# GpSimd's share of the low parts of P waits for VectorE's last low part instead of the first chunk's cast

**Profiler page.** One profiled execution on the slowest core, in us unless ns is written; L12 is line 12 of the kernel. 1 busy time (PEld: TensorE's weight loads), 2 busy tenths in 40 slices (PEclk: granted clock), 3 DMA queues, 4 the chain that ended last, 5 costly groups with the idle time before them and its releaser, 6 DMA issues.

```text
span 438.9 us, 11248 instructions
## 1 busy us (share of the span) xinstructions
PE 393.9 (90%) x4535; PEld 298.5 (68%) x4535; DVE 316.8 (72%) x843; ACT 253.2 (58%) x399; POOL 205.5 (47%) x173
## 2 busy tenths in 40 slices
PE   1889999577988999998999998999998979789992
PEld 1847677346877887687787686888586866557671
DVE  7787777529999977299878499877589887554321
ACT  5802555065876786477887477778386760235450
POOL 5474255247445453254353266655157560341556
PEclk9999999898999999999999999999999998989997
DMA  8943742136000000000000000000000010116621
GB/s 251 374 188 96 216 125 77 33 98 219 3 1 1 2 4 1 1 25 3 1 2 4 1 25 14 9 8 2 1 25 9 15 38 1 36 45 190 185 91 38
DMA packets 26252, 27.03 MB, mean 62 GB/s; under 512 B 2768, under 2 KB 21663, under 8 KB 25928
## 3 DMA queue, kind: packets, MB, share of 16 engines
q1 hardware_dynamic: 23766, 22.02, 16.0%
q0 software_dynamic: 2304, 4.25, 3.0%
q10 hardware_dynamic: 130, 0.04, 0.0%
HBM read 18.30 MB, written 9.58 MB: 64 GB/s over the span
## 4 chain that ended last, share of the span: by engine, by line
PE 65%; DVE 21%; issue 8%; ACT 2%; POOL 2%; DMA 1%; POOLq 0%; DVEq 0%; ACTq 0%
PE sc L869 8%; DVE Pl L1376 8%; DVE Ph L1371 7%; PE sc L715 7%; PE pj L724 6%; PE pj L839 6%; PE tT L918 5%; PE cx L901 4%; PE cx L903 3%; PE cx L902 3%; PE pj L849 3%; PE tT L655 3%; PE pj L869 2%; PE pj L918 2%; PE sc L648 2%
## 5 line engine op out<-in xcount | busy, mean ns | idle before, releaser
L869 PE MATMUL sc<-Tq,Tk 64*128 64x128 f32 (+2 forms) x640 | 78.6, 345 | 0.0
L901 PE MATMUL cx<-Vh,Ph 128*128 128x65 f16 x630 | 65.7, 197 | 12.3 <-DVE Pl L1376 7.9
L901 PEld LDWEIGHTS cx<-Vh,Ph 128*128 128x128 f16 x630 | 58.3, 98 | 18.5 <-POOL Vl L414 7.6
L869 PEld LDWEIGHTS sc<-Tq,Tk 64*128 64x128 f32 x640 | 62.3, 187 | 11.6
L902 PE MATMUL cx<-Vl,Ph 128*128 128x64 f16 x630 | 65.5, 195 | 0.0
L903 PE MATMUL cx<-Vh,Pl 128*128 128x65 f16 x630 | 65.2, 195 | 0.0
L1371 DVE CAST Ph<-Pf 128x1024 f16<-128x1024 f32 (+1 forms) x48 | 49.6, 1036 | 14.6 <-ACT Pf L591 14.4
L902 PEld LDWEIGHTS cx<-Vl,Ph 128*128 128x128 f16 x630 | 58.7, 100 | 0.5 <-issue 0.3
L903 PEld LDWEIGHTS cx<-Vh,Pl 128*128 128x128 f16 x630 | 58.8, 99 | 0.0
L504 ACT ACTIVATE hT<-sc,RT 128x320 f32<-128x320 f32 x64 | 33.7, 527 | 30.6 <-PE sc L715 30.0
L1371 DVE CAST Ph<-Wf 128x1024 f16<-128x1024 f32 (+1 forms) x48 | 43.9, 915 | 6.6 <-ACT Wf L591 6.6
(11 more groups left out here) (247 smaller groups left out, 991.5 us busy)
## 6 DMA issues: line engine op xcount, KB each, us to landing
W<-in_L_ffn_w SPq DMA_DIRECT2D x32, 256.0 KB, 3.1
disp<-empty SPq DMA_DIRECT2D x2, 1320.0 KB, 7.7
XE<-disp SPq DMA_DIRECT2D x18, 132.0 KB, 2.4
X<-xmid SPq DMA_DIRECT2D x4, 256.0 KB, 3.5
out<-X SPq DMA_DIRECT2D x4, 256.0 KB, 2.3
XR<-disp SPq DMA_DIRECT2D x18, 33.0 KB, 2.2
X<-in_L_attn_states SPq DMA_DIRECT2D x2, 256.0 KB, 3.3
X<-in_L_attn_states SPq DMA_DIRECT2D x1, 512.0 KB, 4.9
```

The lines of the kernel that those rows point to most:

```text
L869: m = mm(score_bank(h, c)[:, o + x:o + y], Tk[u][half(h), q:q + P], Tq[u][half(h), q + x:q + y], start=False, stop=last and (c, h) != (2, 0))
L901: mm(bank[:, o:o + HD + 1], Ph[u][:, h, a:a + P], Vh[u][:, kt, h, :], start=kt == 0, stop=False)
```

**Old kernel.**

| | before |
|---|---|
| median of 3 runs | 440.94 us (439.9 to 441.31) |
| the profiled execution, its own time | 440.64 us |
| its span in the trace | 438.9 us |
| PE busy | 393.9 us (90%) |
| DVE busy | 316.8 us (72%) |
| ACT busy | 253.2 us (58%) |
| POOL busy | 205.5 us (47%) |
| PE's context product, idle before it | 12.3 us, 7.9 of it until DVE's `Pl` |
| POOL `Pl`, 32 instructions | 69.8 us, 2.18 each |

**Computes.**

```python
x = x + 0.5 * _L0_ffn_ref(_layernorm(x), gate_w, w1, b1, w2, b2)      # 8 experts, capacity 320, DFF 512
x = x + _L0_attn_ref(_layernorm(x), Wq, bq, Wk, bk, Wv, bv, Wo, bo)   # 4 sequences of 512, 16 heads of 64
x = x + 0.5 * _L0_ffn_ref(_layernorm(x), gate_w, w1, b1, w2, b2)

# in _L0_attn_ref
q, k, v = (proj(Wq, bq), proj(Wk, bk), proj(Wv, bv))                  # proj: tanh(states @ W + bias)
alpha = jnp.einsum('bhqd,bhkd->bhqk', q, k) / jnp.sqrt(jnp.float32(d))
alpha = jnp.where(causal, alpha, jnp.finfo(jnp.float32).min)
alpha = jax.nn.softmax(alpha, axis=-1)
ctx = jnp.einsum('bhqk,bhkd->bhqd', alpha, v)
return jnp.tanh(ctx @ Wo + bo)
```

**Patch.** GpSimd's subtraction for chunk 0 of pair `s` waits for both of VectorE's low parts of that pair (chunks 1 and 2) in place of the cast of chunk 0. Nothing else differs.

```diff
             def p_low(s, u):
-                pool.wait_ge(S["p_hi"], 3 * s + 1)
+                pool.wait_ge(S["p_lo_v"], 2 * s + 2)
                 low(Pl[u][:, :, 0:GN], Pf[u][:, :, 0:GN], Ph[u][:, :, 0:GN], S["p_lo_p"])
```

**Estimate beforehand.** TensorE was taken to set attention's pace, 7.17 us a plain pair. Losses of 18 us in plain steps, 1 us in 11 others and 1.5 us for the last pair sum to 20.5 us, giving 461.5 us, range 454 to 469.

**Effect.** Slower: a run takes 5.7% more time than it did.

The changed kernel takes 465.99 us (median of 4 runs, 464.43 to 468.1) against 440.74 us (439.9 to 441.31): a ratio of 1.057, 95% interval 1.0543 to 1.0597. The profiled execution took 464.43 us with a span of 462.7 us, 23.8 us over the span of before.

The account below looks back on a forecast made before the run.

Parts of the forecast that it names:

- The loop of 8.2 us: Attention, context to context through GpSimd's low part: 8.2 us a round, about 1.05 over the plain pair's 7.17.
- The second cast shrinks: VectorE's second cast, 1.68 us while GpSimd runs, shrinks to about 0.7; the next pair's first cast meets GpSimd, hidden.
- the three steps with the output projection: Three of 31 intervals: the previous batch's output projection keeps TensorE busy for 7 us and hides the wait.
- 17 steps at 1.05: About 17 plain intervals of attention lose 1.05 us each, 18 us.
- The other 11 steps: Intervals with layer-norm or routing work on VectorE, partly running beside GpSimd: 0.1 us each, 1 us.
- The last pair: The last pair of attention adds 1.5 us.
- The way to a faster kernel: VectorE's lows a microsecond earlier, TensorE's 7.9 us of waits vanish, GpSimd hidden: 434 us; chance of over 0.3% faster 0.05.

**Why the prediction was right in its kind and somewhat low.**

The prediction was slower, 461.5 us in a range of 454 to 469; measured were 465.99 us. The mechanism that it named, a longer loop from pair to pair, is the main cause. That its sum came so near is in part luck: it put what the loop costs in plain steps 3.4 us too high and the rest 6.7 us too low.

The main cause of the slowdown is that GpSimd's subtraction (2.13 us) became the last link of the loop from one pair's context to the next: context, V product, transposes, second context half, normalisation, VectorE's low parts, and then GpSimd's. The loop takes 8.27 us where a step took 7.17 to 7.61 before. In 16 of the 31 intervals from pair to pair this makes 14.6 of the 21.9 us that attention lost. Two runs bear it out. With the loop made longer by a small DMA copy that the context waits for (1.91 us from VectorE's last low part to the context, where the changed kernel has 2.31) and GpSimd left where it was, plain steps (those in which VectorE has next to no work beside the pair's own) went from 7.17 to 7.83 us, and the rest of the round, 5.92 us, is that of the changed kernel, 5.96; the same copies with nothing waiting for them left plain steps at 7.17. And with the changed kernel's context no longer waiting for GpSimd's low part and reading the high part in its place, plain steps fell from 8.27 to about 7.4 us and the kernel to 455.5 us.

The second cause is collisions. That last run still lay 14.5 us over before. VectorE's casts and its operations with two inputs in SBUF take turns with GpSimd's subtraction, so the moved subtraction stretches what VectorE does next. A layer-norm operation on 4 columns took 2.12 us in place of 0.16, and the first cast 1.60 in place of 0.69. Not all of VectorE's work is held up: a statistics instruction of the layer norm took 0.29 us in the changed kernel in the midst of GpSimd's subtraction. TensorE's waits for VectorE's normalisation went from 2.1 to 9.9 us. The two causes overlap and cannot be added: where the loop makes TensorE wait anyway, a stretched operation is partly hidden. What each would cost alone in the whole kernel was not settled, since the copies that stood in for the loop cost 5.8 us by themselves, about 4.2 of them behind attention, where they kept back the token loads of the next stage. The Trainium skill, SBUF — State Buffer, section "Who interferes with whom", says that a VectorE instruction with two SBUF inputs contends with a GpSimd instruction that reads SBUF, and that the loser blocks for the whole of the other. The trace agrees: with GpSimd started one low part earlier than in the changed kernel, VectorE's last low part took 2.50 us in place of 0.69 and ended 0.54 us after GpSimd's; and the normalisation, whose other input is in PSUM, took its usual 0.42 us in the kernel before, though GpSimd's subtraction ran all the while.

Point by point:

- The loop of 8.2 us, 1.05 over the step: right, 8.27 and 1.10. Two of its terms were a little off and cancel. In the kernel before the first context half began 1.01 us before the V product (235.34 and 236.35) and not 0.91, and the normalisation up to the first low part took 0.60 us in the changed kernel, not 0.79, as the freed cast no longer stands in front of it.
- The second cast shrinks to about 0.7 us, the first one meets GpSimd and hides behind the context half: right in plain steps (0.68; 1.60, done 0.65 us before it is needed).
- No loss in the three steps with the output projection: right, 14.04, 15.13 and 15.13 us in both kernels.
- 17 steps at 1.05, 18 us: somewhat high, 16 steps lost 14.6 us. Nine had 7.17 to 7.39 us before and lost 9.9 us, seven had 7.6 and lost 4.7.
- The other 11 steps, with layer-norm or routing work on VectorE, counted at 0.1 us each, 1 us: this is the term that was mis-sized. The 12 intervals with other VectorE work lost 7.3 us. The prediction let this work run beside GpSimd; the trace shows operations of it standing still behind GpSimd. The loop has a share here too: lifting those of the 12 that were under 8.27 us to that length makes 2.0 us. The trace of before held the hint, the cast of 1.68 us that met GpSimd's subtraction, and it was used for the casts alone.
- The last pair, 1.5 us: 2.3 us behind the start of the last step, 0.4 gained ahead of the first.
- The way to a faster kernel, VectorE's low parts coming a microsecond earlier and GpSimd hidden by the score products: it failed at both halves. The freed cast brought the low parts forward by 0.2 us in plain steps, and TensorE had finished the score products and stood idle 1.04 us for GpSimd in each.

**What to carry to other kernels.**

Work on a side engine that feeds the bottleneck should start at the first moment its input is there; before moving it behind another engine's work, add up the round from consumer to consumer and compare it with the bottleneck's step. Where two engines exclude one another, its place also decides which operation is stretched: here the original start met, in plain steps, the one cast whose delay hid behind TensorE's second context half, and a start one cast later, still in time for the context, cost 16.6 us. Small operations were no safer than large ones in this: one of 0.16 us stood still for 2 us of GpSimd's.

**What the runs showed that was not expected.**

A start of GpSimd just one cast later was expected to cost 8 us at most and cost 16.6 (457.62 us), because the stretched low part of chunk 1 (2.02 us in place of 1.22) held back VectorE's last one until V's low part had started on GpSimd (1.49 us in place of 0.69). And with the wait for GpSimd taken away, some steps became longer than in the changed kernel (10.85 us in place of 9.92, 11.66 in place of 10.43): time won in plain steps was lost again where VectorE's stretched work set the pace.
